# A fused attention and feed-forward kernel: shift rows made by query halves, value weights scaled on GpSimd, the means' product moved behind scores

**Profiler page.** The page is one execution under the profiler, slowest core; times in us unless marked ns, Lnnn a source line. Parts: engine busy times, 40 slices in busy tenths (PEclk is TensorE's granted clock), DMA queues, the critical chain, the costliest instruction groups (busy, mean ns, idle before and its releaser), DMA issues.

```text
span 48.6 us, 923 instructions; the slowest of 8 cores (47.9 to 48.7 us)
## 1 busy us (share of the span) xinstructions
PE 43.0 (88%) x338; PEld 27.2 (56%) x338; DVE 32.0 (66%) x73; ACT 26.1 (54%) x57; POOL 24.1 (50%) x31
## 2 busy tenths in 40 slices
PE   3999999799979899999999999998599979999700
PEld 1337445469737433158477767950577468689500
DVE  1503774999958989000956999995779571899820
ACT  0929049996698870080199849575706943330000
POOL 5903603799573000999300499973699500681000
PEclk9999999999999999999999999999999999999999
DMA  0399499899988989998720000000000000000032
GB/s 0 115 272 161 135 393 270 172 244 413 344 172 320 347 246 300 351 368 310 284 115 20 7 0 0 0 7 0 0 0 13 0 7 0 0 0 0 0 115 100
DMA packets 2964, 6.81 MB, mean 140 GB/s; under 512 B 816, under 2 KB 1392, under 8 KB 2704
## 3 DMA queue, kind: packets, MB, share of 16 engines
q1 hardware_dynamic: 2672, 6.36, 44.2%
q10 hardware_dynamic: 288, 0.39, 2.4%
HBM read 6.49 MB, written 0.26 MB: 139 GB/s over the span
## 4 chain that ended last, share of the span: by engine, by line
PE 56%; ACT 12%; POOL 12%; DVE 9%; issue 5%; ACTq 0%; POOLq 0%; DVEq 0%
PE banks L423 10%; PE banks L477 8%; PE banks L678 7%; POOL w L944 6%; ACT prob L335 4%; PE banks L533 4%; POOL w_lo L938 3%; ACT prob L395 3%; PE banks L462 3%; PE banks L448 2%; PE banks L655 2%; PE banks L615 2%; POOL rstd L890 2%; PE banks L463 2%; PE banks L440 2%
## 5 line engine op out<-in xcount | busy, mean ns | idle before, releaser
L423 PE MATMUL banks<-const-bfloat16-1.0 128*128 128x512 bf16 (+1 forms) x18 | 6.5, 485 | 0.8 <-PEq L1024 0.8
L938 POOL TENSOR_TENSOR w_lo<-w,w_hi 128x512 fp32r<-128x512 f32 x4 | 5.5, 1386 | 0.4 <-DVE wq_s L802 0.4
L890 POOL TENSOR_TENSOR rstd<-var_eps,neg_half 128x1 f32<-128x1 f32 x4 | 2.2, 556 | 6.7 <-DVE var_eps L707 6.7
L724 DVE TENSOR_REDUCE neg_max<-banks 128x2 f32<-128x1024 f32 x4 | 4.6, 1218 | 1.0 <-PE banks L448 1.0
L931 POOL TENSOR_TENSOR kern_half<-kern 128x512 f32<-128x512 f32 x2 | 2.6, 1303 | 4.5 <-DVE prob_sum L747 4.5
L423 PEld LDWEIGHTS banks<-const-bfloat16-1.0 128*128 128x128 bf16 x18 | 2.2, 128 | 4.3 <-issue 3.4
L552 PE MATMUL banks<-kern,x1t 128*128 128x256 f32 x16 | 4.5, 392 | 0.0
L335 ACT ACTIVATE prob<-banks 128x1024 f32<-128x1024 f32 (+1 forms) x5 | 4.1, 853 | 0.6 <-PE banks L463 0.6
L743 DVE TENSOR_TENSOR pair_sum<-prob 128x512 f32<-128x512 f32 x4 | 3.6, 895 | 0.9 <-ACT prob L335 0.9
L477 PE MATMUL banks<-prob,v 128*64 128x512 f32 x16 | 3.7, 599 | 0.2 <-ACT prob L335 0.2
L462 PE MATMUL banks<-qa,ca 128*128 128x512 f32 x8 | 3.5, 432 | 0.4 <-ACT qa L330 0.4
(11 more groups left out here) (140 smaller groups left out, 100.6 us busy)
## 6 DMA issues: line engine op xcount, KB each, us to landing
lora_ab<-in_lora_ab SPq DMA_DIRECT2D x4, 512.0 KB, 8.3
kern<-in_kern SPq DMA_DIRECT2D x1, 1024.0 KB, 13.0
q_scale<-in_q_scale SPq DMA_DIRECT2D x1, 1024.0 KB, 17.8
bias_rows<-in_bias_rows SPq DMA_DIRECT2D x1, 512.0 KB, 14.9
pack_c<-in_pack_c SPq DMA_DIRECT2D x1, 321.0 KB, 14.9
ctx<-in_ctx ACTq DMA_DIRECT2D x1, 256.0 KB, 2.8
x_in<-in_x SPq DMA_DIRECT2D x1, 256.0 KB, 3.5
xt_in<-in_xt SPq DMA_DIRECT2D x1, 256.0 KB, 8.1
```

What stands on the lines that cost most here:

```text
L423: mm(bank[b][:, 0:width], idle_stationary, idle_moving[:, 0:width], start=True, stop=True)
L724: v.tensor_reduce(neg_max[:, b, 2 * g:2 * g + 2], pair(b, g)[:], AX.X, ALU.max, negate=True).then_inc(max_done, 1)
L938: g.tensor_tensor(w1_lo[:, k, :], w1[:, k, :], w1_hi[:, k, :].bitcast(F32), ALU.subtract).then_inc(w1_lo_done, 1)
```

**Starting point.**

| what | value |
|---|---|
| time, median of 3 runs | 50.19 us (50.09 to 51.16) |
| the profiled execution's own time | 50.7 us |
| its span, the page's core (all cores) | 48.6 us (47.9 to 48.7) |
| TensorE busy, share of the span | 43.0 us, 88% |
| VectorE busy | 32.0 us, 66% |
| ScalarE busy | 26.1 us, 54% |
| GpSimd busy | 24.1 us, 50% |
| granted TensorE clock, every core | 0.999 to 1.000 |

**Computes.**

```python
# x, ctx: (16, 64, 512); layer 0 attention, then three further residual steps
q = jnp.einsum('dc,bct->btd', Wq, init) + bq        # init = ctx
k = jnp.einsum('dc,bct->bdt', Wk, init) + bk[None, :, None]
attention = jax.nn.softmax(jnp.einsum('btd,bds->bts', q, k), axis=-1)
v = jnp.einsum('oc,bct->bto', Wv, layernorm(x)) + bv
out = jnp.einsum('bts,bsc->bct', attention, v)
x = x + jnp.tanh(g_xattn[0]) * out
x = x + jnp.tanh(g_ffn[0]) * ffn0(layernorm(x))     # kernel plus two low-rank terms
x = x + jnp.tanh(g_xattn[1]) * xattn1(layernorm(x), ctx, ctx)
x = x + jnp.tanh(g_ffn[1]) * ffn1(layernorm(x))     # int8 weights, scale for each block
```

**Modification.** Each batch's maxima are turned and copied in two halves of 256 queries, each after its own `maximum`; ScalarE copies three halves, VectorE the last. `tanh` of the gates goes ahead of the two `query_whole` on ScalarE. GpSimd scales the value weights by the gate and the inverse root in one operation, where ScalarE did two. The means' product moves from ahead of the first `max_row` to between the two halves of the second batch's scores; VectorE reads it from PSUM, so ScalarE's negated copy `u_neg` is gone. The making of `gate_select` moves behind the first two `sum_pair`, `bv0_g` stays ahead of them. One filler matmul (`keep_warm(1, 1)`) is removed.

```diff
 # ScalarE
+            act.wait_ge(pack_b_in, 16)
+            A(tg[:], gates, ACT.Tanh).then_inc(tg_done, 1)
             query_whole(0)
             query_whole(1)
-            act.wait_ge(pack_b_in, 16)
-            A(tg[:], gates, ACT.Tanh).then_inc(tg_done, 1)
...
-            A(tg_rstd[:], tg[:, GX0:GX0 + 1], ACT.Copy, scale=rstd[0][:]).then_inc(tr_done, 1)
-            act.wait_ge(tr_done, 1)
-            A(wv0_g[:], wv0_t, ACT.Copy, scale=tg_rstd[:]).then_inc(wv0_done, 1)
...
-            def shift_row(b):
+            def shift_row(b, h):
...
-                act.wait_ge(row_ready, b + 1)
-                A(qa[MAX_ROW:MAX_ROW + 1, b, :], bank[4 * b][0:1, :], ACT.Copy).then_inc(row_done, 1)
+                act.wait_ge(row_ready, 2 * b + h + 1)
+                A(qa[MAX_ROW:MAX_ROW + 1, b, HALF[h]], bank[4 * b + 2 * h][0:1, 0:T // 2], ACT.Copy).then_inc(row_done, 1)
...
-            act.wait_ge(u_ready, 1)
-            A(u_neg[:], bank[1][:, 0:P], ACT.Copy, scale=-1.0).then_inc(u_done, 1)
-            shift_row(0)
+            shift_row(0, 0)
+            shift_row(0, 1)
             act.wait_ge(v0_ready, 1)
             A(v0[:, :, :, 0:C], bank[3].rearrange("p (c b o) -> p c b o", c=KC, b=PB), ACT.Copy).then_inc(v0_done, 1)
+            shift_row(1, 0)
             exponentials(0, 0, [both])
-            shift_row(1)
             exponentials(0, 1, [both])
             exponentials(1, 0, [both])
             exponentials(1, 1, [one, two])
 # TensorE
-            def max_row(b):
+            def max_row(b, h):
...
-                pe.wait_ge(max_done, 2 * b + 2)
-                for c in range(KC):
-                    last = turn(bank[4 * b][0:1, cols(c)], neg_max[:, b, c:c + 1], ident)
+                pe.wait_ge(max_done, 2 * b + h + 1)
+                for j in range(2):
+                    last = turn(bank[4 * b + 2 * h][0:1, cols(j)], neg_max[:, b, 2 * h + j:2 * h + j + 1], ident)
                 last.then_inc(row_ready, 1)
...
             natural(1, 0)
+            pe.wait_ge(pack_b_in, 16)
+            max_row(0, 0)
             pe.wait_ge(q_full_done, 2)
             natural(1, 1)
-            pe.wait_ge(max_done, 1)
-            keep_warm(1, 1)
+            max_row(0, 1)
             pe.wait_ge(wv0_done, 1)
-            mm(bank[1][:, 0:P], mean_var[0][:, 0:1].broadcast_to([P, P]), wv0_g[:], start=True, stop=True).then_inc(u_ready, 1)
-            pe.wait_ge(pack_b_in, 16)
-            max_row(0)
             for c in range(KC):
                 last = mm(bank[3][:, cols(c)], x_in[:, cols(c)], wv0_g[:], start=True, stop=True)
             last.then_inc(v0_ready, 1)
 
+            max_row(1, 0)
             operands(0)
-            pe.wait_ge(u_done, 1)
             transposed(0, 0)
-            max_row(1)
+            transposed(0, 1).then_inc(tr_ready, 1)
             pe.wait_ge(v0_done, 1)
-            transposed(0, 1)
+            transposed(0, 2)
+            max_row(1, 1)
+            transposed(0, 3).then_inc(tr_ready, 1)
             operands(1)
             transposed(1, 0)
-            transposed(1, 1)
+            transposed(1, 1).then_inc(tr_ready, 1)
+            pe.wait_ge(exp_done, 1)
+            mm(bank[1][:, 0:P], mean_var[0][:, 0:1].broadcast_to([P, P]), wv0_g[:], start=True, stop=True).then_inc(u_ready, 1)
+            transposed(1, 2)
+            transposed(1, 3).then_inc(tr_ready, 1)
 # VectorE
             v.tensor_copy(qb[0:C, 1, :], qa[0:C, 1, :].bitcast(F32)).then_inc(qb_hi1_done, 1)
+            dve.wait_ge(row_ready, 4)
+            v.tensor_copy(qa[MAX_ROW:MAX_ROW + 1, 1, HALF[1]], bank[6][0:1, 0:T // 2]).then_inc(row_last_done, 1)
+            dve.wait_ge(bv0_in, 16)
+            dve.wait_ge(u_ready, 1)
+            dve.wait_ge(tg_done, 1)
+            v.scalar_tensor_tensor(out=bv0_g[:], in0=bv0_row[:], scalar=tg[:, GX0:GX0 + 1], in1=bank[1][:, 0:P],
+                                   op0=ALU.mult, op1=ALU.subtract).then_inc(bv0_done, 1)
...
+            sum_pair(0, 0, 1)
+            sum_pair(0, 1, 2)
             dve.wait_ge(pack_b_in, 16)
             v.tensor_tensor(gate_select[:], rank_mask.unsqueeze(1).broadcast_to([P, LORA_PARTS, R]),
                             lora_gate.unsqueeze(2).broadcast_to([P, LORA_PARTS, R]), ALU.mult).then_inc(select_done, 1)
-            dve.wait_ge(bv0_in, 16)
-            dve.wait_ge(u_done, 1)
-            v.scalar_tensor_tensor(out=bv0_g[:], in0=bv0_row[:], scalar=tg[:, GX0:GX0 + 1], in1=u_neg[:],
-                                   op0=ALU.mult, op1=ALU.add).then_inc(bv0_done, 1)
...
-            sum_pair(0, 0, 1)
-            sum_pair(0, 1, 2)
             sum_all(0)
             sum_pair(1, 0, 3)
             sum_pair(1, 1, 5)
             sum_all(1)
 # GpSimd
             inverse_root(0)
             pool.wait_ge(rstd_done[0], 1)
+            pool.wait_ge(tg_done, 1)
+            g.tensor_scalar(wv0_g[:], wv0_t, rstd[0][:], tg[:, GX0:GX0 + 1], ALU.mult, ALU.mult).then_inc(wv0_done, 1)
+            pool.wait_ge(wv0_done, 1)
             query_low(0)
```

More of the change, by code:

```diff
@@ L134, in flamingo_pair @@
         shift_g = [sb(f"shift_g{i}", [P, 1]) for i in range(4)]
-        tg_rstd = sb("tg_rstd", [P, 1])
         m_sb = sb("m_sb", [P, V1C])
@@ L147, in flamingo_pair @@
         v0 = sb("v0", [P, KC, PB, C])
-        u_neg = sb("u_neg", [P, P])
         den = sb("den", [P, T // 2])
@@ L209, in flamingo_pair @@
         qb_hi0_done, qb_hi1_done = sem("qb_hi0_done"), sem("qb_hi1_done")
-        tr_done, u_ready = sem("tr_done"), sem("u_ready")
-        u_done, den_done, den_t_ready = sem("u_done"), sem("den_done"), sem("den_t_ready")
+        u_ready = sem("u_ready")
+        den_done, den_t_ready = sem("den_done"), sem("den_t_ready")
         cb_hi0_done, cb_hi1_done = sem("cb_hi0_done"), sem("cb_hi1_done")
@@ L219, in flamingo_pair @@
         rg_done = [sem(f"rg_done{i}") for i in range(4)]
-        nat_ready, max_done, row_ready, row_done = sem("nat_ready"), sem("max_done"), sem("row_ready"), sem("row_done")
+        nat_ready, max_done, row_ready = sem("nat_ready"), sem("max_done"), sem("row_ready")
+        row_done, row_last_done = sem("row_done"), sem("row_last_done")
         v0_ready, v0_done, tr_ready, exp_done = sem("v0_ready"), sem("v0_done"), sem("tr_ready"), sem("exp_done")
@@ L314, in _ @@
               bias=qk_bias[:]).then_inc(qa_done, 1)
+            act.wait_ge(pack_b_in, 16)
+            A(tg[:], gates, ACT.Tanh).then_inc(tg_done, 1)
             query_whole(0)
             query_whole(1)
-            act.wait_ge(pack_b_in, 16)
-            A(tg[:], gates, ACT.Tanh).then_inc(tg_done, 1)
-            act.wait_ge(tg_done, 1)
-            act.wait_ge(rstd_done[0], 1)
-            A(tg_rstd[:], tg[:, GX0:GX0 + 1], ACT.Copy, scale=rstd[0][:]).then_inc(tr_done, 1)
-            act.wait_ge(tr_done, 1)
-            A(wv0_g[:], wv0_t, ACT.Copy, scale=tg_rstd[:]).then_inc(wv0_done, 1)
             act.wait_ge(qa_done, 2)
             A(qb[0:C, 0, :], qa[0:C, 0, :].bitcast(F32), ACT.Copy).then_inc(qb_hi0_done, 1)
-            def shift_row(b):
-                act.wait_ge(row_ready, b + 1)
-                A(qa[MAX_ROW:MAX_ROW + 1, b, :], bank[4 * b][0:1, :], ACT.Copy).then_inc(row_done, 1)
+            def shift_row(b, h):
+                act.wait_ge(row_ready, 2 * b + h + 1)
+                A(qa[MAX_ROW:MAX_ROW + 1, b, HALF[h]], bank[4 * b + 2 * h][0:1, 0:T // 2], ACT.Copy).then_inc(row_done, 1)
             def exponentials(b, g, parts):
@@ L449, in natural, with transposed @@
                 last.then_inc(nat_ready, 1)
-            def max_row(b):
-                pe.wait_ge(max_done, 2 * b + 2)
-                for c in range(KC):
-                    last = turn(bank[4 * b][0:1, cols(c)], neg_max[:, b, c:c + 1], ident)
+            def max_row(b, h):
+                pe.wait_ge(max_done, 2 * b + h + 1)
+                for j in range(2):
+                    last = turn(bank[4 * b + 2 * h][0:1, cols(j)], neg_max[:, b, 2 * h + j:2 * h + j + 1], ident)
                 last.then_inc(row_ready, 1)
[L458 to L464, removed]
+            def transposed(b, c):
+                g, j = c // 2, c % 2
+                mm(pair(b, g)[:, j, :], ca[:, b, cols(c)], qa[:, b, :], start=True, stop=False)
+                return mm(pair(b, g)[:, j, :], cb[:, b, cols(c)], qb[:, b, :], start=False, stop=True)
             def operands(b):
-                pe.wait_ge(row_done, b + 1)
+                pe.wait_ge(row_done, b + 2)
+                if b == 1:
+                    pe.wait_ge(row_last_done, 1)
                 pe.wait_ge(cb_hi0_done if b == 0 else cb_hi1_done, 1)
@@ L731, in _ @@
             v.tensor_copy(qb[0:C, 1, :], qa[0:C, 1, :].bitcast(F32)).then_inc(qb_hi1_done, 1)
-            dve.wait_ge(pack_b_in, 16)
-            v.tensor_tensor(gate_select[:], rank_mask.unsqueeze(1).broadcast_to([P, LORA_PARTS, R]),
-                            lora_gate.unsqueeze(2).broadcast_to([P, LORA_PARTS, R]), ALU.mult).then_inc(select_done, 1)
```

(12 more changed lines are left out.)

**Estimate beforehand.** The path was taken to run through TensorE and ScalarE; of 0.8 us gained there, VectorE's later sums were to leave about 0.1 to 0.2. The forecast was 50.0 us, range 49.3 to 50.6.

**Outcome.** Run time went up by 1.8%.

The changed kernel took 51.56 us (median of 4 runs, 51.16 to 51.99) where the kernel before took 50.47 (50.09 to 51.16). The ratio is 1.0178, with a 95% interval of 1.011 to 1.0246; it leaves out the slow executions of both kernels, so it isn't the quotient of the two medians. The changed kernel is slower by more than the scatter, where 50.0 us and little change were forecast.

The account below looks back on a forecast made before the run.

Parts of the forecast that it names:

- the second batch's scores, released by the row of maxima, start earlier: TensorE, second batch: scores start near 14.1, weighted values near 16.3 and end near 19.9, about 0.8 us earlier.
- the bias holds the sums up: VectorE's queue: the bias waits for the means' product, near 15.1 to 15.4; first sum starts near 15.7 instead of 14.23.
- the addition and the first sum slow each other: GpSimd beside VectorE: first sum ends near 17.3, last sum near 21.1 instead of 19.56.
- the case that the two don't hold each other up: Addition and sum without contention: the sums end near 20.3, some 0.7 us are kept, time 49.5 us.
- the second half of the denominators then ends at 21.4 "as before": TensorE after the last sum: denominators end near 21.4, leaving about 0.1 to 0.2 of the 0.8 us gained.
- the kernel would be slower if the sum stretched the addition and the sums so ended 0.5 us later still: Slower case: GpSimd's addition, delayed by the sum, stretches both; sums end 0.5 us later still, time 50.7 us.

**Why the prediction was wrong.**

Little change was forecast, 50.0 us, and the kernel became slower by 1 to 2%. The main cause: the denominators of the softmax need VectorE's sums, and these came too late. VectorE makes the bias ahead of its sums, and the bias needs the means' product, which the change moved from ahead of the transposed scores to the middle of the second batch's. So VectorE sat idle for 1.60 us, its first sum started at 16.09 us instead of 14.23, and it took 1.77 us instead of 0.68 because GpSimd's residual addition, released by the same bias, ran beside it. The last sum ended at 21.19 instead of 19.56. With the product alone put back early, and all the rest of the change kept, the kernel took 50.32 us against 50.67 before on the same chip (ratio 0.9926), where the changed kernel took 51.32 (1.0116). With the product alone moved in the kernel before it took 51.44 (1.0146).

- That the second batch's scores, released by the row of maxima, start earlier: right in kind, too large in size. The forecast was 14.1 for the scores, 16.3 for the weighted values and 19.9 for their end, 0.8 us earlier. The trace shows 14.32, 16.61 and 20.26, 0.56 earlier. VectorE's copy of the last half row, which the scores wait for, ended only at 14.22, so they started 0.2 us after the forecast, and from there to the weighted values it took 2.29 us instead of 2.2. The inserted product was cheap: the next score product started 0.37 us after the one ahead (15.10 to 15.47), where 0.23 is usual, so it cost TensorE 0.14.
- That the bias holds the sums up and that the addition and the first sum slow each other: right. The last sum's end was forecast for 21.1 and came at 21.19, but by luck, from errors that cancel: the first sum started 0.4 us later than forecast (16.09, not 15.7) and lasted 0.2 longer (1.77, not 1.6), and the operations behind it took 3.33 us (17.86 to 21.19), not the 3.8 that were counted. With the addition put behind the last sum, the first sum took 0.68 us though it began just as late, and the kernel took 50.25 us (0.9902). The late start and the slow first sum are both needed for the loss: taking away either removes it. For the case that the two don't hold each other up, 0.7 us had been forecast as gain; with the addition out of the way the distance from the first score product to the first turned numerator fell by 0.56 us, from 14.79 to 14.23.
- That the second half of the denominators then ends at 21.4 "as before", so that 0.1 to 0.2 us are left of the gain: this step failed. It gave the second half about 0.3 us after the last sum, half of the 0.64 that the eight products took as one piece. Started on its own it needed 0.06 us from the sum's end to the first product and 0.62 to the last result (21.25 to 21.87; the last two start at 21.48 and last 0.39). In the kernel before the result stood at 21.40. The term was mis-sized by about 0.4 us (0.68 instead of 0.3); with the last sum's 0.09 that makes a lag of 0.47, where none and a small gain had been forecast. The lag is 0.9% of 50.19 us, and the rest of the program carried it to the end (the last VectorE operation started at 46.56 instead of 46.07). The loss was 1.8% in the first runs and 1.2% when the same kernel was measured again; what goes beyond the spans' 1.0% is not explained.
- That the kernel would be slower if the sum stretched the addition and the sums so ended 0.5 us later still: the stretch is there (1.56 us instead of 1.30), but it isn't what decided, as the sums ended where they were forecast.

On the contention the Trainium skill, page "SBUF — State Buffer", section "Who interferes with whom", says that a VectorE instruction with two inputs in SBUF contends with a GpSimd instruction that reads SBUF. The trace agrees: 1.77 us against 0.68 for the sum, 1.56 against 1.28 for the addition. The same section calls the port pair that the two engines share an exclusive lock and lets the order of issue decide which of them is blocked. The kernel before fits that: the addition started 0.35 us ahead and kept its length (1.30 us), the sum took 1.50. The changed kernel doesn't: by its row the sum started 0.25 us ahead of the addition and still took 1.1 us more, and both grew, so the measurement decides.

**What to carry to other kernels.**

When an operation is moved to a place where its engine has room, follow its result: what stands behind the consumer in that engine's queue inherits the delay, here a chain of six VectorE sums that had had 1.2 us to spare. Operations of two engines that slow each other should be kept apart when one of them is on the way to a wait and the other isn't; here one moved wait on GpSimd was worth 2% of the time (51.32 to 50.25 us). And a part of a batch of matmuls that must wait for its own input can cost nearly as much as the whole batch: here the second four denominator products took 0.62 us to their last result, all eight in one piece 0.64.

**What was not expected of the hardware.**

The overlap of the sum and the addition gained almost nothing: from 16.09 to 17.90 us the two took 1.81 us, and one after the other they take 1.96 (0.68 plus 1.28).

How the loss is shared hung on who started first in other rows: VectorE's two dequantising operations took 2.37 us and GpSimd's two scalings 3.46 where VectorE started 0.04 us ahead (core 2 with the addition behind the sums), and 3.05 and 2.95 where GpSimd started 0.45 ahead (core 2 of the kernel before).

VectorE's eight operations that read the numerators from PSUM did not suffer in this way: on the cores shown they took 1.63 us in all, before and after, though in the changed kernel GpSimd's sum of the kernel rows ran beside them from 23.92 to 25.19. The Trainium skill, page "SBUF — State Buffer", section "Who interferes with whom", says that a VectorE instruction with at most one SBUF input, outside the modes in which it uses two ports (copies and casts can enter them), doesn't contend with GpSimd; the trace agrees.

Once the sums were out of the way, a transfer showed up behind them. In the kernel with the addition behind the sums, the numerators on core 4 were turned at 21.64, 0.55 us earlier than the 22.19 of the kernel before, but the second layer norm's input was made at 31.08, only 0.35 earlier than the 31.43 of before. Between the two GpSimd waited for the scales of the int8 weights:

```profile
27.66 2.95 POOL L947 TENSOR_TENSOR w<-q_f,q_scale 128x512 f32<-128x512 f32 x2 [0.16 <-DMA q_scale<-in_q_scale]
...
27.92 3.24 DVE L772 TENSOR_TENSOR w<-q_words,q_scale 128x512 f32<-128x512 int8 x2
```

VectorE's dequantisation, ahead of that input in its queue, took 3.24 us there instead of 3.05. On core 7 of the same execution, which turned its numerators at 21.65 and didn't wait for the scales, it took 3.05, and the input was made at 30.89, the whole 0.54 us earlier. So that wait cost core 4 about 0.2 us. How much more a faster start could bring with that transfer where it is was not tried.
